# Eight-core gated cross-attention network: reordering the maxima, the transposed row and the heads in two attention layers, with other warming matmuls

## The diff under test

1. The step `row` is cut in two. `top` (VectorE: negated maxima into `mx`) comes first, `row` (transpose, split, placing) later. Between them lie `heads` of group g - 1, which used to come one exponential step earlier, and one `weigh`; in layer 1 also the sixth `exp` with its `weigh`.
2. Two maxima of group 1 are drawn right behind the first `row`, ahead of the first `exp`; in layer 1, each group's last step is followed by the first two maxima of the group after next.
3. The statistics of the context rows go in four parts of three chunks, the last three of them behind maxima of group 2, where they were two parts of six in one stretch.
4. Matmuls for the clock: nine at the start, two and one around the transposition of the tokens; two behind each maximum of layer 0's first half (none before), three fewer behind the first row, two ahead of the first `exp` of a layer.
5. The values of chunks 0 to 7 go through the ring and chunks 8 to 11 through bank 6, where it was the other way round.
6. The six copies that make `select` go from ScalarE to GpSimd.

```diff
-    steps = maxes(0) + [("row", 0)]
+    steps = maxes(0) + [("top", 0), ("row", 0)] + maxes(1)[:EARLY_MAXES]
+    early = EARLY_MAXES                                  # 2
     for g in range(GROUPS):
-        ahead = maxes(g + 1) if g + 1 < GROUPS else []
+        ahead = maxes(g + 1)[early:] if g + 1 < GROUPS else []
+        early = EARLY_MAXES * layer
...
             if len(unweighed) > LAG:
                 steps.append(("weigh",) + unweighed.pop(0))
-            if k == LAG + 1 and g > 0:
-                steps.append(("heads", g - 1))
             steps += ahead[placed + 1:until]
             placed = until
             if k == MAX_STEPS and ahead:
+                steps.append(("top", g + 1))
+            if k == MAX_STEPS and g > 0:
+                steps.append(("heads", g - 1))
+            if k == MAX_STEPS and ahead:
+                steps.append(("weigh",) + unweighed.pop(0))
+            if k == MAX_STEPS + layer and ahead:
                 steps.append(("row", g + 1))
-                steps.append(("weigh",) + unweighed.pop(0))
             if k == LAG and g > 0:
                 steps.append(("gather", g - 1))
+        if layer and g + 2 < GROUPS:
+            steps += maxes(g + 2)[:EARLY_MAXES]
...
-    later = {("row", 1): ("context_stats", 0), ("exp", 1, 0): ("context_stats", 1), ("exp", 3, 1): ("key_mask",),
+    later = {("row", 1): ("context_stats", 0), ("max", 2, 0, 0): ("context_stats", 1),
+             ("max", 2, 1, 0): ("context_stats", 2), ("max", 2, 2, 0): ("context_stats", 3), ("exp", 3, 1): ("key_mask",),
...
# TensorE, the step max
-                        if layer == 0 and g == 0 and half:
-                            if i == 0:
-
-                                pe.wait_ge(sem("first_values_copied"), 1)
-                            keep_clock(1)
+                        if layer == 0 and g == 0:
+                            keep_clock(1 if half else 2)
# TensorE, the steps row and exp
-                        if step[1] == 0:
-                            keep_clock(3)
...
                         if cp == 0:
+                            if g == 0:
+                                keep_clock(2)
...
+            def warm_clock(n):
+
+                pe.wait_ge(sem("ones_set"), 1)
+                unit = ones.bitcast(BF16)[:, 0:128]
+                for _ in range(n):
+                    mm(bank(5, 128, 512), unit, bc(unit, [128, 4, 128], 1))
+
+            warm_clock(9)
             pe.wait_ge(sem("tokens_loaded"), 16)
...
+            warm_clock(2)
             turn_tokens(0)
+            warm_clock(1)
...
# VectorE, the step row becomes top and row
-                    elif kind == "row":
+                    elif kind == "top":
                         g = step[1]
                         await_taken()
...
                         i.then_inc(sem("max_ready"), 1)
+                    elif kind == "row":
+                        g = step[1]
                         s = ring.take(dve, use, "dve")
...
# VectorE, the step context_stats
-                        chunks = range(6 * step[1], 6 * step[1] + 6)
+                        chunks = range(3 * step[1], 3 * step[1] + 3)
...
# select: from ScalarE, ahead of its first keys, to GpSimd, behind its first memsets
+            for r, part in enumerate(QUERY_PART):
+                i = pool.tensor_copy(select[:, part, :, r:STACK:COPIES], identb[:, :].rearrange("p (h d) -> p h d", h=H // 2))
+            i.then_inc(sem("select_placed"), 1)
```

More of the change, by code:

```diff
@@ L110 @@
 MAX_STEPS = 4
+EARLY_MAXES = 2
 LAG = 2
@@ L440, in values @@
             def values(layer, half):
-                if (layer, half) == (0, 0):
+                if (layer, half) == (0, 1):
                     pe.wait_ge(sem("accumulators_set"), 1)
-                    s, full = 6, sem("first_values_drawn")
+                    s, full = 6, sem("late_values_drawn")
                 else:
@@ L545, in attention @@
                             if layer == 0:
-                                pe.wait_ge(sem("first_values_copied"), 1)
-                            ring.after_emptied(pe, ("values%d" % layer, 1))
+                                pe.wait_ge(sem("late_values_copied"), 1)
+                            ring.after_emptied(pe, ("values%d" % layer, 1 if layer else 0))
                         if GROUPS * layer + g >= 2 and source == "exp" and step[3] == 0:
@@ L1028, in copy_values @@
             def copy_values(layer, half):
-                if (layer, half) == (0, 0):
-                    act.wait_ge(sem("first_values_drawn"), 1)
+                if (layer, half) == (0, 1):
+                    act.wait_ge(sem("late_values_drawn"), 1)
                     s = 6
@@ L1038, in copy_values @@
                                  slot(s, CK, BANK).rearrange("p a (c h d) -> p (a c) h d", h=H, d=HD))
+                    taken(i)
+                else:
+                    act.copy(Vo[0:CK, layer, 8:NCH - 1, :, 0:HD], by_head(CK, 0, 3))
+                    i = act.copy(Vo[0:LAST, layer, NCH - 1, :, 0:HD],
+                                 bank(s, LAST, BANK)[:, 3 * D:4 * D].rearrange("p (h d) -> p h d", h=H))
                     if layer:
@@ L1041, in copy_values @@
                     else:
[L1042 to L1046, removed]
+                        i.then_inc(sem("late_values_copied"), 1)
             def place_queries(layer, half):
@@ L1153, in _ @@
             act.dma_start(mask_rows_in, A["mask_rows"]).then_inc(sem("mask_rows_loaded"), 16)
[L1154 to L1158, removed]
             act.wait_ge(sem("key_bias_set"), 1)
@@ L1172, in _ @@
             act.wait_ge(sem("value_ones_set"), 1)
-            for half in (1, 0):
+            for half in range(2):
                 copy_values(0, half)
@@ L1366, in _ @@
             pool.memset(own_Vo[:, :, HD], 1.0).then_inc(sem("value_ones_set"), 1)
+            pool.wait_ge(sem("identb_loaded"), 16)
+            pool.wait_ge(sem("select_cleared"), 1)
+            for r, part in enumerate(QUERY_PART):
+                i = pool.tensor_copy(select[:, part, :, r:STACK:COPIES], identb[:, :].rearrange("p (h d) -> p h d", h=H // 2))
+            i.then_inc(sem("select_placed"), 1)
             def fill(words, rows, value):
@@ L1660, in attention @@
                             i = dve.bn_aggr(moments[0:CK, c, :], stats6[0:CK, c, :])
-                        if step[1] == 1:
+                        if step[1] == 3:
                             link(i)
@@ L1762, in _ @@
             dve.memset(warm[:, :], 0.0).then_inc(sem("zeros_set"), 1)
+            dve.memset(ones[:, :], 1.0).then_inc(sem("ones_set"), 1)
             dve.memset(ctxn[:, NCH - 1, :], 0.0)
@@ L1766, in _ @@
             dve.memset(kbias[:, :], 0.0)
-            dve.memset(ones[:, :], 1.0)
             dve.memset(psum[:, 6:8, :], 1.0).then_inc(sem("accumulators_set"), 1)
```

## The computation

```python
x = x + tanh(g_xattn[0]) * L0_xattn(layernorm(x), ctx, ctx, mask, ...)   # 1444 keys, masked
x = x + tanh(g_ffn[0])   * L0_ffn(layernorm(x), ...)
x = x + tanh(g_xattn[1]) * L1_xattn(layernorm(x), ctx, ...)              # 1444 keys, and 100 of its own
...
# L0_xattn
attn = einsum('bhqc,bhkc->bhqk', qh, kh) * SCALE
attn = softmax(where(mask == 0, -inf, attn), axis=-1)
out  = einsum('bhqk,bhkc->bhqc', attn, vh)
# L1_xattn: two softmaxes, over the context's keys and the tokens' own
out = h_main * (1 - gate) + h_aux * gate
```

## Baseline

| what | before |
|---|---|
| median of 3 runs | 318.53 us (317.94 to 320.61) |
| the profiled execution | 320.05 us, span 318.2 us on its slowest core (core 6) |
| spans of the eight cores | 313.7 (core 5) to 318.2 us (core 6) |
| mean granted TensorE clock | 0.978 on core 6, 0.995 on core 5 |
| busy, share of the span | PE 89%, PEld 55%, DVE 65%, ACT 55%, POOL 37% |
| chain that ended last | PE 58%, DVE 25%, ACT 7%, issue 4%, DMA 3%, SPq 2% |

### One profiled run, no edit

How to read it: one execution, slowest core, us unless ns; L and a number is a source line. 1 busy time by engine, 2 the same in 40 slices (tenths; PEclk the granted TensorE clock), 3 DMA queues, 4 the chain that set the end, 5 groups by cost and what they waited for, 6 DMA issues and landing times.

```text
span 318.2 us, 5764 instructions; the slowest of 8 cores (313.7 to 318.2 us)
## 1 busy us (share of the span) xinstructions
PE 283.5 (89%) x2174; PEld 174.3 (55%) x2174; DVE 208.1 (65%) x502; ACT 174.0 (55%) x357; POOL 117.7 (37%) x150
## 2 busy tenths in 40 slices
PE   2978979899988898989899889999799999899896
PEld 1644545666655535555654354444365666555696
DVE  4486875547255569788745368999999940336552
ACT  3641435656646435544655655899857934143272
POOL 4062958133851858905964395000000000011120
PEclk9987989999999999999999999999999999979999
DMA  6457699713000100000000000000000000486000
GB/s 146 135 164 174 111 290 317 179 49 96 0 2 0 21 0 0 2 2 3 3 2 0 0 2 0 0 0 1 3 0 0 2 0 0 87 278 257 0 3 6
DMA packets 10518, 18.58 MB, mean 58 GB/s; under 512 B 3180, under 2 KB 8984, under 8 KB 9980
## 3 DMA queue, kind: packets, MB, share of 16 engines
q1 hardware_dynamic: 10238, 17.62, 19.8%
q10 hardware_dynamic: 254, 0.61, 0.7%
HBM read 13.59 MB, written 0.05 MB: 43 GB/s over the span
## 4 chain that ended last, share of the span: by engine, by line
PE 58%; DVE 25%; ACT 7%; issue 4%; DMA 3%; SPq 2%; POOL 1%; DVEq 0%; ACTq 0%; POOLq 0%
PE psum L401 54%; DVE tops L1596 6%; DVE M L1917 5%; DVE arena L1930 3%; DMA ctxT<-in_ctxT 2%; SPq L2136 1%; DVE queries L1626 1%; ACT arena L1268 1%; DVE stats L1657 1%; POOL row_stat L1355 1%; DMA arena<-arena 1%; DVE hl L1622 1%; PE psum L800 1%; DVE mask_words L1591 1%; ACT arena L1316 1%
## 5 line engine op out<-in xcount | busy, mean ns | idle before, releaser
L1086 ACT ACTIVATE arena<-psum 121x800 f32<-121x800 f32 x40 | 33.5, 839 | 41.3 <-PE psum L401 41.3
L1355 POOL TENSOR_TENSOR row_stat<-row_stat,exponents 100x1 f32<-100x1 f32 x9 | 4.9, 545 | 108.3 <-DVE row_stat L1542 108.3
L1591 DVE CUSTOM_DVE_ANT_0 mask_words<-psum,mask_words 100x722 bf16<-100x722 f32 x32 | 28.6, 908 | 15.1 <-PE psum L401 14.6
L401 PE MATMUL psum<-arena 121*9 121x100 f32 (+4 forms) x888 | 37.8, 252 | 0.0
L401 PE MATMUL psum<-qeff,xkT 128*121 128x400 f32 (+2 forms) x104 | 36.9, 505 | 0.9 <-ACT arena L1268 0.9
L401 PE MATMUL psum<-arena,queries 96*100 96x361 bf16 (+1 forms) x144 | 33.4, 326 | 3.8 <-DMA arena<-arena 1.7
L1431 POOL TENSOR_TENSOR rk<-n,exponents 121x16 f32<-121x16 f32 x12 | 35.8, 2981 | 1.0
L401 PE MATMUL psum<-arena,ctxn 121*128 121x400 f32 (+1 forms) x96 | 34.1, 503 | 1.2 <-ACT arena L1280 1.2
L1268 ACT ACTIVATE arena<-psum,kbias,rk 121x100 f32<-121x100 f32 x88 | 29.7, 444 | 6.9 <-PE psum L401 6.9
L1596 DVE TENSOR_REDUCE tops<-psum 100x1 f32<-100x722 f32 x32 | 27.4, 905 | 7.6 <-PE psum L401 7.5
L401 PEld LDWEIGHTS psum<-arena 121*9 121x9 f32 (+4 forms) x888 | 25.6, 97 | 10.9 <-issue 7.4
(11 more groups left out here) (412 smaller groups left out, 470.0 us busy)
## 6 DMA issues: line engine op xcount, KB each, us to landing
arena<-in_expert_W SPq DMA_DIRECT2D x2, 2048.0 KB, 15.8
arena<-arena SPq DMA_DIRECT2D x18, 180.5 KB, 3.8
pack_layer<-in_layer SPq DMA_DIRECT2D x1, 2757.0 KB, 17.9
pack_layer<-in_layer SPq DMA_DIRECT2D x1, 1681.5 KB, 10.7
arena<-arena SPq DMA_DIRECT2D x12, 90.2 KB, 2.1
ctxT<-in_ctxT SPq DMA_DIRECT2D x2, 361.0 KB, 7.1
pack_layer<-in_layer SPq DMA_DIRECT2D x1, 696.5 KB, 19.8
ctxn<-in_ctx SPq DMA_DIRECT2D x1, 665.5 KB
```

The lines of the kernel that those rows point to most:

```text
L401: return pe.matmul(o, l, r, start=start, stop=stop, skip_group_check=True)
L1086: taken(act.activation(P3[0:CK, d % PROBS, :, :], slot(s, CK, GW), ACT.Exp))
L1591: last = dve.tensor_tensor_reduce(masked[:, n % 2, :, :], slot(s, T, KQ), mask_rows[:, k0:k0 + 2 * KQ].rearrange("p (a k) -> p a k", a=2), ...
```

## Expected

TensorE was taken to carry the chain, losing time behind VectorE at rows of maxima and then at half clock. Gains in the first stretch, statistics and rows of maxima sum to 10 us on the slowest core: 308.5 us, range 303.5 to 314.0.

## On the chip

Slower: a run takes 1.2% more time than it did.

The changed kernel took 323.72 us (median of 6 executions, 323.01 to 324.92) against 319.13 us before (317.94 to 320.61): ratio 1.0118, interval 1.0074 to 1.0162. It is slower, by 1.2%. On the chip of the first four experiments cores 4 to 7 ran slower at a lower clock in nearly every execution, of the kernel before too (their mean granted clock was 0.964 to 0.981 there), so for these experiments the median span of cores 0 to 3 over all executions is given beside the time, and that span is what is compared.

A forecast was written before the change was run, and what follows sets the result against it.

The forecast's parts named there:

- beside the chain, about 0: `select` on GpSimd, the order of the values and the first warming lie off TensorE's chain: about 0.
- The exchange of the values: Layer 0's values drawn through ring and banks in another order: beside the chain, about 0.
- The first stretch: Up to the first row: clock holds or returns earlier, three idle matmuls gone, 1.5 us; two early maxima, 1.5 us.
- the two early maxima: Behind the first row: they use the time VectorE places it and leave two fewer to the loop, 1.5 us.
- The statistics in four parts: Group 1 of layer 0: split, they fit into VectorE's gaps, 2.0 us, and about 1 us of clock.
- The rows of maxima: Both layers: other work fills the wait for `mx`, 3 us; layer 1's early maxima give 1 us more.
- The strongest way to the other side: Early maxima hold two of three ring slots: 0.9 us lost at five groups, 322 us; slower by over 1%: 0.03.

The follow-up runs named there:

- the first four experiments: Changed kernel with select back, 325.05 us; kernel before with select on GpSimd, 324.67 us, or reordered steps, 321.06 us; changed kernel with ternary sums later, 325.68 us.
- the new order alone: Kernel before with only parts 1 to 3 of the change, warming, select and values as before: 321.06 us beside 321.8 us of the kernel before.

## Looking back

### Why the prediction was wrong

The forecast was 308.5 us, 10 us faster; the kernel became 4.6 us slower (319.13 to 323.72 us). Two things failed: two terms put at 0 cost about 2.3 and 1.1 us, and of the 10 us of gains no kernel that was run shows more than about 1 us in its time or its median span.

**The main cause of the loss is a step that was put down as "beside the chain, about 0": the six copies that make `select`, moved from ScalarE to GpSimd.** On GpSimd they run at the same moment at which VectorE normalises the tokens, and that one instruction takes 3.40 us instead of 0.80 us: it ends 0.08 us behind the last copy. The transposition of the tokens, the queries and the first keys all wait for it, on every core. The Trainium skill says why such a thing can be (SBUF — State Buffer, "Who interferes with whom"): VectorE in a two-port mode, which a `tensor_scalar` can enter, and GpSimd share one port pair, and whichever comes second "fully blocks". The trace agrees, with the addition that VectorE waited through the whole run of six copies (2.73 us), not only through one. That the port is the reason was not tested here: the runs show the delay and what removes it. With this move alone added to the kernel before, the first keys came 1.9 us later in the median of the cores, and the median span of cores 0 to 3 went from 314.7 to 317.0 us, 2.3 us more. With `select` back and no warming at the start the changed kernel took 320.79 us against 319.35 us (ratio 1.0026, interval 0.9993 to 1.006), and with `select` and the order of the values back, and without the clock matmuls that the new order made room for, 318.63 us (0.9995, 0.9954 to 1.0036), where the change itself on that chip took 323.13 us (1.0116, 1.0045 to 1.0186). The error in reading was to ask only which engine is free. The move took work from ScalarE, which was not late, and put it beside the one VectorE instruction that the queries wait for. The trace before had a sign of it: that instruction took 0.80 us beside a GpSimd memset, and about 0.35 us at the later normalisations, where no such work lay beside it.

**The exchange of the values was also put at 0, and is the second loss.** Values 0 to 7 used to go to banks of their own; through the ring they wait 1.4 to 2.1 us for a pair that VectorE must read, and so stand directly ahead of the first maxima. Without warming that costs 1.2 us at the first maxima (10.4 us behind the first keys, against 9.1 us with the new order alone on the kernel before). It makes bank 7 free for matmuls that hold the clock, and these give about as much back by the first row. With the warming it is not given back: `select` back alone has the first row at 25.6 us, `select` and the values back at 24.5 us. In the whole time the step from `select` back without warming to `select` and the values back with it is 320.79 to 318.63 us; how much of that is the warming was not told apart.

**The first stretch: right in mechanism, too large in size.** The clock was forecast to hold from 21 to 28 us, worth 1.5 us. It holds (1.00 for 0.51), and in the kernel without those matmuls (`select` and the values back) it fell again on five of eight cores (0.50 to 0.67 from 20 to 24 us). From the first maxima to the first row the median core needs 8.0 us instead of 8.9 us; from the first row to the second it gains 1.0 us of the 1.5 us forecast for the two early maxima. Together that is 1.9 us, less than the 3.0 us by which the first maxima had come later.

**The statistics in four parts: 3 us were forecast, next to nothing came.** The wait of 2.0 us is gone, but a wait of 0.6 us for the affine columns follows, the matmuls around it are tiny, and on five of eight cores the clock fell there (0.72 or less from 48 to 54 us). The cores whose clock held passed from the second row to the third in 17.0 us (18.2 us before), the others in 18.6 to 20.5 us (up to 19.5 us before). The gain is thus 1.1 us where the clock holds, and whether it holds changes from run to run: with the new order alone six of eight cores took 17.0 us.

**The rows of maxima: 4 us were forecast; the gain was given back in the same layers.** The step that failed is to take a wait that vanishes for time that is gained. In layer 0's third group the span from row to row grew by 1.1 us on the typical core (17.5 to 18.6 us): `heads` and a `weigh` now stand ahead of the row, so less is left to draw while VectorE places it, and placing took 1.15 to 1.33 us in place of 0.57 us on seven cores, with GpSimd busy beside it. On the eighth core GpSimd had ended before; there placing took 0.57 us and the span was 17.9 us. So about 0.7 us of the 1.1 us goes with the slow placing, VectorE beside GpSimd once more. In layer 1 one group gained 1.1 us (12.5 to 11.4 us) and the next lost 1.5 us on six cores (12.9 to 14.4 us). There the early maxima held ring slots while VectorE first did 1.3 us of sums for a later layer: TensorE waited 1.8 us, and then drew at half clock; on the two cores whose clock held the span stayed at 12.9 us. With these sums behind the early maxima the span was 12.9 us again. The new order alone, on the kernel before, left the median span of cores 0 to 3 at 314.65 us against 314.7 us.

**The strongest way to the other side** was named as early maxima that hold ring slots, at 322 us. It does occur, at that one place in layer 1, with 1.5 us lost where 0.9 us at each of five groups was named, a figure that no row had shown; but it is not what made the kernel slower: the order alone is level. That 322 us lies near the measured time is chance.

What stays open: by the median span of all cores the change cost 2.9 us on the second chip (318.1 against 315.2 us). With `select` back and no warming 315.75 us are left, with `select` and the values back 314.4 us, 0.8 us less than before. The time, which is that of the slowest core, grew by more, 4.6 and 3.8 us on two chips. The rest shows as clock that falls at other places from core to core, and in the profiled execution as a clock of 0.81 on two cores from about 290 us on, about 3.5 us there. Whether the change brings that about was not tested. The undoing of `select` alone brought the first row back to 25.6 us, but its span on cores 0 to 3, on a chip without the changed kernel beside it, was still 1.3 us over the kernel before.

### What to carry to other kernels

Moving work to an idle GpSimd need not be free for VectorE: look up what VectorE does in those microseconds, and whether that is the chain. A wait that a reordering fills is gained only if the engine which was waited for is not asked to do as much somewhere else; follow the next two waits, and who holds the buffers, before you count it. Work from a later stage that stands ahead of an early buffer's reader belongs behind it.

### What was not expected of the hardware

Six GpSimd copies in a row held one VectorE instruction for their whole length: 3.39 and 3.40 us in two kernels, for 0.80 us without them. Later in the changed kernel a placing on VectorE took 1.15 to 1.33 us beside GpSimd's work and 0.57 us on the one core where that work had ended.

The clock column reads 1.00 from the start up to its first recorded change, whatever the matmuls do. Before, eight records of the first keys took 4.2 to 5.2 us in windows that read 1.00; behind warming matmuls and without the stop on VectorE the same eight took 2.7 to 3.0 us on 15 of 16 cores of two kernels. The durations, not the column, tell the clock up to that change. In the changed kernel the stop of 2.2 us lay between warming and keys, and the keys took 4.72 us on the slowest core: the warming was lost to it. On cores 0, 3 and 7 the column itself shows the fall there, 0.50 from 10 to 14 us.

A third clock, 0.81, was granted for long stretches on some cores. The Trainium skill (TensorE: Matmul & The Clock Gate, Part 1) tells of a limiter that takes a whole die to 13/16 once three of its cores run dense matmuls. The figure agrees with the 0.81; the extent does not, as the changed kernel's trace shows it on cores 4 and 5, with 1.00 on cores 6 and 7 of the same die from 290 to 310 us.
